# Two more additions of a curvature layer done by accumulating DMAs, with its products, clips and inverses reordered

**Profile.** One profiled execution on the slowest core, in us unless ns is written; L12 is line 12 of the kernel. 1 busy time (PEld: TensorE's weight loads), 2 busy tenths in 40 slices (PEclk: granted clock), 3 DMA queues, 4 the chain that ended last, 5 costly groups with the idle time before them and its releaser, 6 DMA issues. The chain is left out here.

```text
span 39663.4 us, 500010 instructions
## 1 busy us (share of the span) xinstructions
PE 33469.8 (84%) x184242; PEld 24918.3 (63%) x184242; DVE 32298.3 (81%) x24004; ACT 26244.6 (66%) x21895; POOL 1257.0 (3%) x1124
## 2 busy tenths in 40 slices
PE   8999999999878787877878787877878787787888
PEld 5565656566666666666666666666666666666666
DVE  6666666543899999999999999999999999999954
ACT  5555555552677777777777777777777777777752
POOL 0000000000000000000000000000000000000000
PEclk9999999999989899989989998988989998998999
DMA  1111111138311111111111111111111111111148
GB/s 20 20 20 20 20 20 20 20 91 249 82 36 30 39 27 39 27 39 32 34 39 28 39 27 39 27 39 39 27 39 27 39 27 38 39 27 39 28 148 255
DMA packets 513915, 1875.72 MB, mean 47 GB/s; under 512 B 61248, under 2 KB 211392, under 8 KB 336320
## 3 DMA queue, kind: packets, MB, share of 16 engines
q0 software_dynamic: 115200, 713.08, 9.0%
q1 hardware_dynamic: 359200, 877.37, 8.5%
q10 hardware_dynamic: 38272, 269.24, 2.4%
HBM read 719.58 MB, written 405.28 MB: 28 GB/s over the span
## 5 line engine op out<-in xcount | busy, mean ns | idle before, releaser
L1035 PE MATMUL l_ps<-l_hi,l_mats 128*128 128x510 f32 x46240 | 13427.0, 406 | 5531.2 <-ACT l_d_ux L1061 3156.9
L1035 PEld LDWEIGHTS l_ps<-l_hi,l_mats 128*128 128x128 f32 x46240 | 8908.7, 194 | 7941.5 <-ACT l_d_ux L1061 3218.5
L1035 PE MATMUL l_ps<-l_lo,l_mats 128*128 128x510 f32 x46240 | 13201.5, 401 | 0.0
L1035 PEld LDWEIGHTS l_ps<-l_lo,l_mats 128*128 128x128 f32 x46240 | 8926.7, 193 | 2083.2
L1083 ACT ACTIVATE l_d_uy<-l_g,l_cst 128x2040 f32<-128x2040 f32 (+1 forms) x800 | 1397.5, 1747 | 4282.7 <-DVE l_g L1188 4282.7
L500 DVE TENSOR_REDUCE l_top<-l_ps 128x8 f32<-128x512 f32 x2048 | 1409.3, 688 | 2709.1 <-PE l_ps L240 2708.2
L358 ACT ACTIVATE l_pt<-l_ps 128x512 f32<-128x512 f32 x2048 | 1220.8, 596 | 1832.9 <-PE l_ps L253 1829.8
L240 PE MATMUL l_ps<-l_kz,l_qz 128*64 128x256 f32 x16384 | 2203.1, 391 | 0.0
L269 PE MATMUL l_ps<-l_pt,l_vz 128*32 128x64 f32 x32768 | 2196.6, 220 | 0.0
L1180 DVE TENSOR_TENSOR l_lo<-l_u,l_hi 128x2056 fp32r<-128x2056 f32 (+1 forms) x800 | 1578.8, 1974 | 748.0 <-ACT l_hi L1051 747.9
L269 PEld LDWEIGHTS l_ps<-l_pt,l_vz 128*32 128x32 f32 x32768 | 1876.2, 110 | 332.7 <-issue 331.0
(11 more groups left out here) (165 smaller groups left out, 54563.8 us busy)
## 6 DMA issues: line engine op xcount, KB each, us to landing
l_ux<-l_uy POOLq DMA_DIRECT2D x640, 1024.0 KB, 6.9
l1a_in<-planes SPq DMA_DIRECT2D x85, 1028.0 KB, 4.8
l1b_in<-planes SPq DMA_DIRECT2D x85, 1028.0 KB, 10.7
l3a_in<-planes SPq DMA_DIRECT2D x85, 1028.0 KB, 4.8
l3b_in<-planes SPq DMA_DIRECT2D x85, 1028.0 KB, 10.9
l_xt<-x SPq DMA_DIRECT2D x512, 161.2 KB, 6.6
planes<-l_out SPq DMA_DIRECT2D x512, 128.5 KB, 3.8
l_u<-planes SPq DMA_DIRECT2D x64, 1028.0 KB, 9.4
```

Of the source, the lines that this page charges most:

```text
L1035: mm = nc.tensor.matmul(psum[:, banks(k, o).start + j, 0:NW], mats[:, int(k == STRIP_KIND), index[vert, f / div], :], part[b][:, j, 2 + x: ...
```

**Old kernel.**

- time, median of 3 runs: 39655.05 us (39644.61 to 39678.12)
- the profiled execution's own time: 39665.22 us
- span of the profiled execution: 39663.4 us
- busy over the span: TensorE 84%, VectorE 81%, ScalarE 66%, GpSimd 3%
- VectorE in slices 15 to 38 of 40 (most of layer 2): 90% or more in each
- ScalarE in the same slices: 70 to 79%
- granted clock of TensorE, whole span: 0.931 of full speed
- accumulating DMA of a full chunk: 1024 KB, median 6.9 us from issue to landing

**Task.**

```python
def step(u, _):
    ux, uy, uxx, uxy, uyy = _derivs(u)      # Sobel stencils per channel, each clipped to +-10
    g2 = ux * ux + uy * uy
    denK = jnp.maximum(1.0 + g2, EPS)
    K = jnp.clip((uxx * uyy - uxy * uxy) / (denK * denK + EPS), -5.0, 5.0)
    denH = jnp.sqrt(1.0 + g2 + EPS)
    H = ((1.0 + uy * uy) * uxx - 2.0 * ux * uy * uxy + (1.0 + ux * ux) * uyy) / (2.0 * denH ** 3 + EPS)
    H = jnp.clip(H, -5.0, 5.0)
    diff = jnp.clip(alpha * K + beta * H, -1.0, 1.0)
    u = u + DT * diff                       # DT = 0.01
    u = jnp.pad(u[:, :, 1:-1, 1:-1], ((0, 0), (0, 0), (1, 1), (1, 1)), mode='edge')
    return (u, None)
u, _ = jax.lax.scan(step, x, None, length=10)
return 0.7 * u + 0.3 * x
```

**Patch.** The determinant's subtraction of uxy squared, and the addition of the mixed term to H's numerator, are no longer VectorE instructions: the product uxx*uyy is formed with a minus sign, and two more accumulating DMAs, started by GpSimd on the queue of the first, add the square and the numerator's sum. The signs, beta and the step's 0.01 move into the factors of the two multiplications by the inverses, and the limits of the clips are scaled, so that the update is a plain addition on VectorE. The order of the derivatives, of the clips (four, then the fifth later), of ScalarE's functions and of its copies between them (COPIES_BY) is another, and K comes before H. The first edge copy has a semaphore of its own. The diff, cut to its core:

```diff
@@ -751,10 +751,10 @@
 NW = W - 2
 DERIVS = {
-    "uyy": ("DD", 64, {-2: 1, -1: 4, 0: 6, 1: 4, 2: 1}),
-    "uxy": ("DS", 64, {-2: -1, -1: -2, 1: 2, 2: 1}),
     "uy": ("D", 8, {-1: 1, 0: 2, 1: 1}),
     "ux": ("S", 8, {-1: -1, 1: 1}),
+    "uxy": ("DS", 64, {-2: -1, -1: -2, 1: 2, 2: 1}),
+    "uyy": ("DD", 64, {-2: 1, -1: 4, 0: 6, 1: 4, 2: 1}),
     "uxx": ("SS", 64, {-2: 1, 0: -2, 2: 1}),
 }
 NAMES = list(DERIVS)
...
@@ -795,11 +795,10 @@
-DVE_OPS = ["uxx_term", "uyy_term", "cross_term", "uxx_uyy", "det", "h_num", "h", "k", "clip_h", "clip_k",
-           "sum", "update", "edges"]
-ACT_OPS = ["uxy2", "uy2", "ux2", "den_k", "ln_h", "pow_h", "ln_k", "ln_h2", "inv_h", "inv_k"]
-
-COPIES_BY = [0, 0, 1, 1, 2, 2, 3, 4, 4, 5]
+DVE_OPS = ["uxx_term", "uyy_term", "uxx_uyy", "cross_term", "k", "clip_k", "h", "clip_h", "sum", "update"]
+ACT_OPS = ["ux2", "uy2", "uxy2", "den_k", "ln_k", "inv_k", "ln_h", "pow_h", "ln_h2", "inv_h"]
+
+COPIES_BY = [0, 0, 3, 3, 3, 4, 4, 4, 5, 5]
 SPLITS = {0: [(0, 2)], 1: [(0, 3)], 2: [(0, 4)], 3: [], 4: []}
 SPLITS_BEHIND = {2: [(1, 0)], 3: [(1, 1)]}
...
@@ -1052,8 +1055,11 @@
         def copy_out(g, s, k, o):
             c = s * KINDS + (k - since[k])
-            reader = {"uyy": "uxx_uyy", "uxy": "cross_term", "uy": "k", "ux": "sum", "uxx": "update"}[NAMES[o]]
-            act.wait_ge(dve_done, dve_at(reader, g, c))
+            if NAMES[o] == "uxx":
+                act.wait_ge(edged, edges_at(g, c))
+            else:
+                reader = {"uyy": "uxx_uyy", "uxy": "cross_term", "uy": "k", "ux": "sum"}[NAMES[o]]
+                act.wait_ge(dve_done, dve_at(reader, g, c))
             for k0, (name, user) in X_AT.items():
                 if name == NAMES[o] and slot[user] == slot[k]:
                     act.wait_ge(mixed, mixed_at(g, k0) - 2 * KINDS)
...
@@ -1067,15 +1073,15 @@
             if op == "uxy2":
                 act.wait_ge(clipped, clip_at("uxy", g, c))
-                act.wait_ge(dve_done, dve_at("det", g, c - 1))
+                act.wait_ge(det, added_at(g, c - 1))
                 nc.scalar.activation(q, deriv(k, "uxy"), ACT.Square).then_inc(act_done, 1)
             elif op == "uy2":
                 act.wait_ge(clipped, clip_at("uy", g, c))
-                act.wait_ge(h_sum, sum_at(g, c - 1))
+                act.wait_ge(h_num, added_at(g, c - 1))
                 nc.scalar.activation(y2, deriv(k, "uy"), ACT.Square).then_inc(act_done, 1)
             elif op == "ux2":
                 act.wait_ge(clipped, clip_at("ux", g, c))
-                act.wait_ge(dve_done, dve_at("h_num", g, c - 1))
+                act.wait_ge(h_sum, added_at(g, c - 1))
                 nc.scalar.activation(x2, deriv(k, "ux"), ACT.Square).then_inc(act_done, 1)
             elif op == "den_k":
                 act.wait_ge(squared, split_at(g, c))
...
@@ -1119,7 +1126,7 @@
                 done = 0
                 for i, op in enumerate(ACT_OPS):
                     function(op, g, s * KINDS + k, k)
-                    if op == "ux2":
+                    if op == "uy2":
                         for ahead_by, k2 in SPLITS[k]:
                             if not (last and ahead_by):
                                 split_hi(g, s + ahead_by, k2)
...
@@ -1154,13 +1161,25 @@
     @block.gpsimd
     def _(pool):
+        def chunk(g, c, k):
+            planes = slice(0, PLANES[k])
+            ux, uxx = (der[slot[k]][n][:, planes, :] for n in ("ux", "uxx"))
+            pool.wait_ge(dve_done, dve_at("uyy_term", g, c))
+            pool.sem_inc(terms_ready, 1)
+            pool.dma_start(uy2[:, planes, :], ux2[:, planes, :], accum_op=ALU.add).then_inc(h_sum, 16)
+            pool.wait_ge(dve_done, dve_at("uxx_uyy", g, c))
+            pool.wait_ge(act_done, act_at("uxy2", g, c))
+            pool.sem_inc(terms_ready, 1)
+            pool.dma_start(uxx, uxy2[:, planes, :], accum_op=ALU.add).then_inc(det, 16)
+            pool.wait_ge(dve_done, dve_at("cross_term", g, c))
+            pool.wait_ge(h_sum, added_at(g, c))
+            pool.sem_inc(terms_ready, 1)
+            pool.dma_start(ux, uy2[:, planes, :], accum_op=ALU.add).then_inc(h_num, 16)
+
         with pool.Fori(0, CHANNELS) as g:
             with pool.Fori(0, STEPS) as s:
                 for k in range(KINDS):
-                    pool.wait_ge(dve_done, dve_at("uyy_term", g, s * KINDS + k))
-                    pool.sem_inc(h_terms, 1)
-                    pool.dma_start(ux2[:, 0:PLANES[k], :], uy2[:, 0:PLANES[k], :], accum_op=ALU.add
-                                   ).then_inc(h_sum, 16)
+                    chunk(g, s * KINDS + k, k)
     @block.vector
     def _(dve):
...
@@ -1170,9 +1189,9 @@
         def clip(ap, low, high):
             return nc.vector.tensor_scalar(ap, ap, high, low, ALU.min, ALU.max)
-        def clips(g, s, k):
-            for o, name in enumerate(NAMES):
-                dve.wait_ge(evac, group_at(g, s, group(k, o)))
+        def clip_derivs(g, s, k, names):
+            for name in names:
+                dve.wait_ge(evac, group_at(g, s, group(k, NAMES.index(name))))
                 clip(deriv(k, name), -10.0, 10.0).then_inc(clipped, 1)
         def split_lo(g, s, k):
...
@@ -1182,64 +1201,64 @@
         def gradient(g, c, k):
             ux, uy = deriv(k, "ux"), deriv(k, "uy")
-            dve.wait_ge(act_done, act_at("ux2", g, c))
+            dve.wait_ge(act_done, act_at("uy2", g, c))
             dve.wait_ge(clipped, clip_at("ux", g, c))
             nc.vector.tensor_tensor(ux, ux, uy, ALU.mult).then_inc(product, 1)
             nc.vector.tensor_tensor(work(g2, k), work(ux2, k), work(uy2, k), ALU.add).then_inc(squared, 1)
+        def edges(g, c, k):
+            own("update", g, c)
+            nc.vector.tensor_copy(u[k][:, :, 1:W + 1:W - 1], u[k][:, :, 2:W:W - 3]).then_inc(edged, 1)
+
         def chunk(g, s, k, last=False, last_step=False, more=False, mixes=()):
             c = s * KINDS + k
-            uyy, uxy, uy, ux, uxx = (deriv(k, n) for n in NAMES)
-            x2, y2, q, gg = (work(t, k) for t in (ux2, uy2, uxy2, g2))
+            s1, k1 = s + (k + 1) // KINDS, (k + 1) % KINDS
+            uy, ux, uxy, uyy, uxx = (deriv(k, n) for n in NAMES)
+            x2, y2, gg = (work(t, k) for t in (ux2, uy2, g2))
             dve.wait_ge(squared, split_at(g, c))
             dve.wait_ge(clipped, clip_at("uxx", g, c))
             nc.vector.scalar_tensor_tensor(out=y2, in0=y2, scalar=1.0, in1=uxx,
                                            op0=ALU.add, op1=ALU.mult).then_inc(dve_done, 1)
             nc.vector.scalar_tensor_tensor(out=x2, in0=x2, scalar=1.0, in1=uyy,
                                            op0=ALU.add, op1=ALU.mult).then_inc(dve_done, 1)
+            own("uxx_term", g, c)
+            nc.vector.scalar_tensor_tensor(out=uxx, in0=uxx, scalar=-1.0, in1=uyy,
+                                           op0=ALU.mult, op1=ALU.mult).then_inc(dve_done, 1)
             dve.wait_ge(product, split_at(g, c))
-            nc.vector.scalar_tensor_tensor(out=ux, in0=ux, scalar=scl[:, 6:7], in1=uxy,
+            nc.vector.scalar_tensor_tensor(out=ux, in0=ux, scalar=-2.0, in1=uxy,
                                            op0=ALU.mult, op1=ALU.mult).then_inc(dve_done, 1)
-            own("uyy_term", g, c)
-            nc.vector.tensor_tensor(uxx, uxx, uyy, ALU.mult).then_inc(dve_done, 1)
             for ahead_by, k2 in SPLITS[k]:
                 if not (last_step and ahead_by):
                     split_lo(g, s + ahead_by, k2)
-            dve.wait_ge(act_done, act_at("uxy2", g, c))
-            own("uxx_uyy", g, c)
-            nc.vector.tensor_tensor(uxx, uxx, q, ALU.subtract).then_inc(dve_done, 1)
             if not last:
-                clips(g, s + (k + 1) // KINDS, (k + 1) % KINDS)
+                clip_derivs(g, s1, k1, NAMES[:4])
             for k0 in mixes:
                 mix(g, k0)
-            dve.wait_ge(h_sum, sum_at(g, c))
-            nc.vector.scalar_tensor_tensor(out=ux, in0=x2, scalar=scl[:, 1:2], in1=ux,
-                                           op0=ALU.mult, op1=ALU.add).then_inc(dve_done, 1)
+            dve.wait_ge(det, added_at(g, c))
+            dve.wait_ge(act_done, act_at("inv_k", g, c))
+            nc.vector.scalar_tensor_tensor(out=uxx, in0=uxx, scalar=scl[:, 6:7], in1=uy,
+                                           op0=ALU.mult, op1=ALU.mult).then_inc(dve_done, 1)
+            own("k", g, c)
+            clip(uxx, scl[:, 3:4], scl[:, 2:3]).then_inc(dve_done, 1)
+            if not last:
+                clip_derivs(g, s1, k1, NAMES[4:])
+            dve.wait_ge(h_num, added_at(g, c))
             dve.wait_ge(act_done, act_at("inv_h", g, c))
-            own("h_num", g, c)
-            nc.vector.tensor_tensor(ux, ux, gg, ALU.mult).then_inc(dve_done, 1)
-            dve.wait_ge(act_done, act_at("inv_k", g, c))
-            nc.vector.scalar_tensor_tensor(out=uxx, in0=uxx, scalar=scl[:, 0:1], in1=uy,
```

(57 more changed lines are left out.)

**Outcome.** Run time went up by 2.8%.

The changed kernel takes 40774.6 us (median of 4 runs, 40747.1 to 40793.45) against 39656.92 us for the kernel before beside it: a ratio of 1.0281, 95% interval 1.0263 to 1.0299, so 1.12 ms slower. The profiled execution's span is 40760.6 us. The forecast was 38500 us.

A forecast was written before the change was run, and what follows sets the result against it. VectorE was taken to bound layer 2; removing 19.9 us per step, kept whole, would give 36.5 ms. Most given back, a step takes 168 instead of 175.2 us, 1.15 ms less: 38500 us, 8 times in 10 between 37100 and 39750.

The forecast's parts named there:

- What VectorE is rid of: Two VectorE instructions per chunk, 2.28 and 2.34 us in a full one; 19.9 us of a step, 3.2 ms over 160 steps.
- ScalarE's stall: ScalarE copies three derivatives in a row, PSUM holds two; it stands about 6 us in front of the uxy copy.
- no dearer than the 6.2 us: ScalarE's wait at the uxy copy costs no more than den_k's earlier wait for VectorE, 849 us in 137 chunks.
- a floor of about 37 us for a full chunk: Lower limit that ScalarE's wait at the uxy copy sets for a full chunk with a full one behind it.
- 37 to 38 and 17, 167 in all: One layer 2 step: four full chunks of 37 to 38 us and a strip of 17, about 167 us.
- The bookkeeping: Step of 168 us instead of 175.2, ends of channels spread over the steps: 160 x 7.2 = 1.15 ms less.
- The DMA waits: After the uyy term the determinant lands 13 us later, H's sum 18; VectorE waits 2 to 3 us per full chunk.
- 11 us of other work in front of the determinant: VectorE work before the determinant's reader, covering part of its DMA's 13 us; about 17 us before H's reader.
- The named way to slower: Accumulating DMAs delay each other beyond 5.2 us per MB, VectorE waits over 6 us more; near 40200 us; slower 0.15.

**Why the prediction was wrong.**

**The main cause.** The changed kernel is slower because ScalarE takes three derivatives in a row out of PSUM, which holds two, and takes the first of them only behind three squares. In an instruction list kept in order this stops TensorE (4.3 us idle in one chunk of the trace, 9.6 in another, then a restart at about half clock) and then ScalarE (6.0 us per full chunk in front of the third copy, 1.5 before), with everything behind it. Placing the same copies early and apart, one line, took the changed kernel from 40774.6 to 38535.2 us, which is 2.24 ms less and 2.9% under the kernel before, with the same DMAs and the same work. With the places of the kernel before, again one line, it took 39112.1 us, 1.4% under the kernel before. So with those places the rest of the change taken together, the two DMAs included, is a gain, and its own places of the copies turn it into a loss.

**What VectorE is rid of: right.** The forecast took 2.28 + 2.34 us out of each full chunk, 19.9 us of a step; VectorE's busy time fell from 162.5 to 143.9 us per step, 18.6 us. It bought no time in the changed kernel, since VectorE then waited 36.5 us per step instead of 12.7.

**ScalarE's stall: foreseen, its price mis-sized.** The forecast said that ScalarE stands about 6 us in front of the third copy, which is what the trace has on average (6.0); but one full copy in four, taken while the strip is worked on, has none of it, and the others have 7.5 to 8.6. It then called that no dearer than the 6.2 us for which den_k, ScalarE's first function behind the gradient, had waited for VectorE before, and set a floor of about 37 us for a full chunk. This step failed. The old wait cost nothing: VectorE was the full engine, and ScalarE only stood for it. The new one is on the loop that sets the pace: with the copies placed early it was gone, and the three chunks that had it fell from 42.1, 38.8 and 39.8 us to 34.3, 35.5 and 37.3. The floor also left out three things: the slow restart, for which uxy took 9.2 us and not 7.7 (eight products at a clock of 0.53, 1.6 us lost), a second wait for TensorE of 1.5 us in front of the uyy copy, and the late start behind the strip, where the first copy began 3.1 us after the gradient did (22122.5 against 22119.4) instead of 0.3 us before it (22022.5 against 22022.8). In one step of the changed kernel's trace (22022.8 to 22200.3 us) the four full chunks took 42.1, 38.8, 39.8 and 37.3 us and the strip 19.5, 177.5 in all, and the mean of 97 steps was 176.5; the forecast had 37 to 38 and 17, 167 in all. Those 9.5 us are 1.5 ms of the 2.3 ms between forecast and measurement.

**The bookkeeping: a plain mistake.** The forecast set 168 us, hardly more than its 167 us of chunks, against 175.2 us for a step of the kernel before; but 175.2 held the ends of channels, and a step without them took 168.7 to 170.1 us. Its own chunks gave a gain of about 2 to 3 us per step, 0.3 to 0.5 ms, not 1.15. This is the other 0.7 ms.

**The DMA waits: landings right, their place wrong, and second in cost.** The forecast had the determinant's DMA land 13 us behind VectorE's uyy term (which the first DMA adds), H's sum 18, and VectorE waiting 2 to 3 us per full chunk. In the fourth chunk of that step VectorE could go on after 12.8 and 17.7 us, and 133 full chunks of the trace show a wait of 1.8 us for the determinant and 0.4 for H's sum on average. But the forecast gave every full chunk 11 us of other work in front of the determinant. The fourth has only 5.7, for its clips are the strip's, and waited 7.1 us; 33 such waits are nearly all of the 242 us that VectorE waited for the determinant, and the other full chunks hardly waited. With all three DMAs cut to a quarter of their bytes (and their sums left incomplete) the kernel took 39443.3 us, 1.33 ms less, with the stall at the third copy unchanged. The named way to slower, DMAs that stretch each other beyond 5.2 us per MB so that VectorE waits over 6 us more per full chunk, is not what happened: the queue needed 5.0 us per MB, and VectorE's waits for the two came to 2.2 us per full chunk.

**The order without the DMAs.** With the two additions back on VectorE and the new order kept, the kernel took 40266.0 us, 0.62 ms over the kernel before. The order loses without the DMAs; the DMAs add 0.5 ms to it, which is what the fourth chunk loses (37.3 us with them, 34.0 without, in each of 160 steps). What the DMAs are worth with well placed copies is open: no run has early copies and the additions on VectorE. Whether the two costs add is open too, for no run took both away.

**What to carry to other kernels.**

Before work is taken off the full engine, find what the next loop costs, by chunk: who frees whose buffer, and what stands in order in front of the freeing instruction. Here a copy out of PSUM was worth most early and alone, since it restarts TensorE; a row of copies longer than PSUM has halves held ScalarE for nearly a whole group of products. A wait of the same length can be free or full price: it was free while another engine was full, and cost time once it lay on the loop that set the pace. An average over chunks hides the one that has no other work to cover a DMA. And compare periods with periods, both with or both without the ends of loops.

**What the runs showed that was not expected.**

TensorE came back slowly here: behind the 4.3 us of idle, eight products took 3.4 us (0.43 each, the 1.2 GHz level), and then 0.23 each. The Trainium skill's page "TensorE: Matmul & The Clock Gate" (Part 1, The HAM clock gate) says that an array left idle falls to half clock; the trace agrees, with a granted clock of 0.53 behind the 4.3 us.

GpSimd's start of a DMA took 0.86 us as a rule, but up to 5.46 us where VectorE's clips (one input, 1.22 us for what two-input instructions need 2.28 us for) ran at the same time. GpSimd of the kernel after, behind a strip:

```profile
22105.48 5.24 POOL L1169 DMA_DIRECT2D l_uy<-l_ux  x1 [22.56 <-DVE l_ux L1222]
22106.88 4.72 POOL L1173 DMA_DIRECT2D l_d_uxx<-l_uxy  x1
22113.71 0.86 POOL L1177 DMA_DIRECT2D l_d_ux<-l_uy  x1 [2.10 <-DMA l_uy<-l_ux]
```

VectorE in these microseconds:

```profile
22106.02 1.22 DVE L1190 TENSOR_SCALAR l_d_uy<-l_d_uy 128x2040 f32<-128x2040 f32 x1
...
22109.41 1.22 DVE L1190 TENSOR_SCALAR l_d_uyy<-l_d_uyy 128x2040 f32<-128x2040 f32 x1
22114.95 0.75 DVE L1239 SCALAR_TENSOR_TENSOR l_d_uxx<-l_d_uxx,l_scl,l_d_uy 128x510 f32<-128x510 f32 x1 [4.31 <-DMA l_d_uxx<-l_uxy]
```

The four clips end at 22110.6, the start that began before them at 22110.7, and only then do the strip's small DMAs run: VectorE waits 4.3 us, and ScalarE's next two squares 3.5 and 2.0 us. Not every step has this. An earlier step of the same kernel, GpSimd with the same clips beside it:

```profile
21228.13 1.84 POOL L1169 DMA_DIRECT2D l_uy<-l_ux  x1 [22.54 <-DVE l_ux L1222]
21228.80 2.35 POOL L1173 DMA_DIRECT2D l_d_uxx<-l_uxy  x1
```

In the stretch from 20000 to 26000 us, without the three strips at ends of channels, the first start took 5.2 us in 21 strips, which then took 19.4 to 19.8 us, and 1.8 us in the other 9, which took 16.0 to 16.3. So a held start costs 3.3 us of its step; as an estimate from these counts, 160 x 0.7 x 3.3 us = 0.4 ms in all. It does not explain the long first chunk behind the strip: that took 42.0 to 42.1 us behind the 9 short strips too. The Trainium skill's page "SBUF — State Buffer" (the trap in its section "SBUF: two separate sides") says that while VectorE runs an operation in a two-port mode, GpSimd is locked out of the port pair that they share and cannot write the descriptors of its DMA. The timing of the held starts agrees; the 9 that got through beside the same clips took 1.8 us, and no run moved the clips to test it.
